# Gram in three parts with other products between, eleven one-hot tables, XT in pairs

## What was changed

Tables 8 and 7 are read as one-hot products ahead of the first tile too, so that nine tables are early, two late, and fifteen are gathered. The dense features move from slot 17 to slot 4, into the second group of transposes. XT keeps two neighbouring samples next to each other for each slot. The gram of the first three tiles is cut into three parts (12, 10 and 10 of 32 rounds), and between the parts stand the halves of the late one-hot product (first tile) or the second layer of the tile before (second and third tile). The last gram is whole and its code begins at an aligned address; the third tile's second and third layers and the last tile's dense product come before it. The early compares on VectorE read the ids where the DMA put them, with the row numbers in a PSUM bank, in place of a copy of the ids that ScalarE makes.

```diff
-PICKED = list(range(19, 26)) + [13, 12]
-FROM = [0] * 7 + [1, 2]
+PICKED = list(range(19, 26)) + [8, 7, 13, 12]
+FROM = [0] * 9 + [1, 2]
...
-DENSE_SLOT = G_TABLES
+DENSE_SLOT = 4
...
-GROUPS = [(0, 4), (4, 8), (8, 11), (11, 14), (14, 16), (16, 18)]
+GROUPS = [(0, 4), (4, 8), (8, 11), (11, 13), (13, 15), (15, 16)]
+DENSE_GROUP = 1
...
-        XT = sb("XT", [P, BATCH, SLOTS])
-        denseT = sb("denseT", [P, P])
+        XT = sb("XT", [P, BATCH // 2, SLOTS, 2])
+        denseT = sb("denseT", [P, 2, P])
...
+        row_ids = bank_gram[:, 0:CH]
...
+        def sample(b):
+            return XT[:, b // 2, :, b % 2]
...
+            def gram(t, first, end):
+                for i in range(first, end):
+                    for s in range(QUADS):
+                        b = t * P + s * ROWS + i
+                        last = nc.tensor.matmul(bank_gram[s * ROWS:s * ROWS + SLOTS, i * ROWS:i * ROWS + SLOTS],
+                                                sample(b), sample(b), start=True, stop=True)
+                if end == ROWS:
+                    last.then_inc(gram_ready, 1)
...
             def tile(t):
                 more = t + 1 < TILES
+                late = EARLY + t < OH_TABLES
+                if not more:
+                    nc.tensor.addr_align(256, max_nops=8)
                 pe.wait_ge(xt_ready[0], (t + 1) * (NG // 2))
                 pe.wait_ge(xt_ready[1], (t + 1) * (NG // 2))
                 pe.wait_ge(picked_out, OH_TABLES - gathered_late(t))
                 if t:
                     pe.wait_ge(gram_spread, 2 * t)
-                for i in range(P // QUADS):
...
-                last.then_inc(gram_ready, 1)
-                if t:
+                else:
+                    pe.wait_ge(pad_zeroed, 1)
+                    pe.wait_ge(dve_onehot, 2 * EARLY)
+                if t == 0:
+                    gram(t, 0, 12)
+                    pick_half(EARLY, 0)
+                    gram(t, 12, 22)
+                    pick_half(EARLY, 1)
+                    gram(t, 22, ROWS)
+                elif more:
+                    gram(t, 0, 12)
+                    wait_first_layer(t - 1)
+                    second_layer(t - 1, 0)
+                    gram(t, 12, 22)
+                    second_layer(t - 1, 1)
+                    gram(t, 22, ROWS)
                     third_layer(t - 1)
...
+                    if late:
+                        pick_rows(EARLY + t)
+                    else:
+                        dense_layer(t)
+                    transpose_group(t + 1, 0)
                 else:
-                    dense_layer(t, sums)
...
+                    gram(t, 0, ROWS)
+                    pe.wait_ge(y_ready, 1)
                 turn_pairs(t, 0)
...
                 if more:
                     transpose_group(t + 1, 3)
...
+                    transpose_group(t + 1, 4)
+                    if t == TILES - 2:
+                        wait_first_layer(t)
+                        second_layer(t, 0)
+                        second_layer(t, 1)
+                        third_layer(t)
+                        dense_layer(t + 1)
+                    transpose_group(t + 1, 5)
+                else:
...
-            after = {1: (0,), 2: (1,), 3: (2, 3), 4: (4, 5)}
+            after = {1: (0,), 2: (1,), 3: (2,), 4: (3,), 5: (4, 5)}
...
         @block.vector
             def compare(k):
-                dve.wait_ge(ids_spread, k + 1)
+                if k < EARLY:
+                    dve.wait_ge(ids_bc_loaded[k], 16)
+                else:
+                    dve.wait_ge(ids_spread, k - EARLY + 1)
...
-                ids = ids_bank(k)[0:P, cols].rearrange("p (a b) -> p a b", a=1)
+                ids = (bank_h2 if k >= EARLY else ids_bc[:, k % RING, :])[0:P, cols].rearrange("p (a b) -> p a b", a=1)
+                own = row_id if k >= EARLY else row_ids
...
             def lay_group(t, g):
                 lo, hi = GROUPS[g]
                 dve.wait_ge(transposed, t * NG + g + 1)
-                nc.vector.tensor_copy(XT[:, t * P:(t + 1) * P, lo:hi].rearrange("p b s -> p s b"),
-                                      bank_xt[0][:, 0:(hi - lo) * P].rearrange("p (s b) -> p s b", b=P)
+                nc.vector.tensor_copy(XT[:, t * P // 2:(t + 1) * P // 2, lo:hi, :].rearrange("p b s h -> p s b h"),
+                                      bank_xt[0][:, 0:(hi - lo) * P].rearrange("p (s b h) -> p s b h", b=P // 2, h=2)
                                       ).then_inc(xt_ready[0], 1)
...
-            after = {2: 0, 4: 2, 6: 4}
+            after = {2: 0, 4: 2, 7: 4}
...
         @block.scalar
             def spread_ids(k):
                 act.wait_ge(ids_bc_loaded[k], 16)
...
-                nc.scalar.copy(ids_bank(k)[0:P, columns(k)],
-                               ids_bc[0:P, k % RING, columns(k)]).then_inc(ids_spread, 1)
+                nc.scalar.copy(bank_h2[0:P, columns(k)], ids_bc[0:P, k % RING, columns(k)]).then_inc(ids_spread, 1)
...
             def take_picked(k):
                 act.wait_ge(picked, k + 1)
                 slot = OH_SLOT + oh_index(k)
-                nc.scalar.copy(XT[:, columns(k), slot:slot + 1].rearrange("p b s -> p s b"),
-                               bank_h1[k % 2][:, columns(k)].rearrange("p (s b) -> p s b", s=1)).then_inc(picked_out, 1)
+                nc.scalar.copy(XT[:, P * FROM[k] // 2:BATCH // 2, slot, :],
+                               bank_h1[k % 2][:, columns(k)].rearrange("p (b h) -> p b h", h=2)).then_inc(picked_out, 1)
...
             def tile(t):
...
-                if more:
+                if t + 1 < TILES - 1:
                     lay_group(t + 1, 5)
...
+                act.wait_ge(h2_sum, t * 2 + 1)
+                nc.scalar.activation(h2T[:, 0, :], h2_sums(t, 0), ACT.Relu, bias=b2_sb[:, 0:1]).then_inc(h2_act, 1)
+                if t == TILES - 2:
+                    act.wait_ge(y_sum, t + 1)
+                    nc.scalar.copy(y_row[:, 0:(t + 1) * P], bank_z[0:1, P:(t + 2) * P]).then_inc(y_ready, 1)
+                    lay_group(t + 1, 5)
...
-            spread_ids(0)
-            after = {3: 1, 4: 3, 6: 5}
+            after = {3: 1, 5: 3, 7: 5}
             for k in range(EARLY):
-                spread_ids(k + 1)
                 take_hi(k)
...
+            spread_ids(EARLY)
             take_hi(EARLY)
```

More of the change, by code:

```diff
@@ L73, in gathers @@
 def gathers(t, g):
-    tables = dict(enumerate(GATHERED))
+    tables = {slot + (slot >= DENSE_SLOT): f for slot, f in enumerate(GATHERED)}
     tables.update((OH_SLOT + oh_index(k), PICKED[k]) for k in range(EARLY, OH_TABLES))
@@ L265, in _, with pick_half @@
         def _(pe):
-            def pick_rows(k):
[L268 to L282, removed]
+            def pick_half(k, n):
+                if n == 0 and k >= 2:
+                    pe.wait_ge(picked_out, k - 1)
+                part = (tab_hi, tab_lo)[n]
+                pe.wait_ge((hi_ready, lo_ready)[n], k + 1)
+                for c in range(CH):
+                    if n == 0 and c == 0:
+                        pe.wait_ge(dve_onehot, 2 * k + 1)
+                    if n == 0 and c == DVE_CH // 2:
+                        pe.wait_ge(dve_onehot, 2 * k + 2)
+                    if n == 0 and c == DVE_CH:
+                        pe.wait_ge(act_onehot, k + 1)
+                    last = nc.tensor.matmul(bank_h1[k % 2][:, columns(k)], part[0:rows_of(c), k % RING, c, :],
+                                            onehot[0:rows_of(c), k % RING, c, columns(k)],
+                                            start=(n == 0 and c == 0), stop=(n == 1 and c == CH - 1))
+                if n == 1:
+                    last.then_inc(picked, 1)
+            def pick_rows(k):
+                pick_half(k, 0)
+                pick_half(k, 1)
             def transpose_group(t, g):
@@ L303, in turn_pairs, with sums, dense_layer @@
                                     pairs[:, q * Z_ROWS:(q + 1) * Z_ROWS], ident[:, :]).then_inc(z_ready, 1)
-            def dense_layer(t, sums):
+            def sums(m):
+                return bank_h1[m // 2][:, (m % 2) * P:(m % 2 + 1) * P]
+            def dense_layer(t):
                 pe.wait_ge(w1s_ready, 1)
-                if t:
-                    pe.wait_ge(h1_act, 2 * t)
-                    pe.wait_ge(h1_dve, 2 * t)
+                pe.wait_ge(picked_out, min(EARLY + t + 1, OH_TABLES))
@@ L311, in dense_layer @@
                 for m in range(M1):
-                    if m % 2 == 0 and EARLY + t < OH_TABLES:
-                        pe.wait_ge(picked_out, EARLY + t + (m // 2 == (EARLY + t) % 2))
-                    nc.tensor.matmul(sums[m], w1s_sb[:, m * P:(m + 1) * P], denseT[:, :],
+                    nc.tensor.matmul(sums(m), w1s_sb[:, m * P:(m + 1) * P], denseT[:, t % 2, :],
                                      start=(m % 2 == 0), stop=False, skip_group_check=True)
+            def gram(t, first, end):
[6 more added lines that the diff above has]
+                    last.then_inc(gram_ready, 1)
```

(81 more changed lines are left out.)

26 lines of the change are left out of this document (10 added, 16 removed).

## The computation

```python
e = stack([tbl_f[ids[:, f]] for f in range(26)], axis=1)      # 512 x 26 x 128
combined = concatenate([dense[:, None, :], e], axis=1)        # 512 x 27 x 128
interactions = einsum('bfd,bgd->bfg', combined, combined)     # the gram of each sample
z = concatenate([dense, interactions[:, TRIU_I, TRIU_J]], axis=1)
h = concatenate([z, dense], axis=1)                           # 512 x 607
h = maximum(h @ W_top1 + b_top1, 0)
h = maximum(h @ W_top2 + b_top2, 0)
y = h @ W_top3
```

## The kernel as it stood

| what | value |
|---|---|
| time, median of 3 runs | 121.55 us (120.54 to 123.13) |
| time of the profiled execution | 118.48 us |
| its span | 116.7 us |
| mean granted TensorE clock | 0.941 |
| TensorE busy | 87.0 us (75%), 1463 instructions |
| VectorE busy | 68.4 us (59%) |
| ScalarE busy | 62.1 us (53%) |
| GpSimd busy | 71.1 us (61%) |
| DMA read | 13.71 MB |
| chain that ended last | TensorE 41%, ScalarE 19%, issue 13%, DMA 13% |

### Its profile

How to read it: one execution, slowest core, us unless ns; L and a number is a source line. 1 busy time by engine, 2 the same in 40 slices (tenths; PEclk the granted TensorE clock), 3 DMA queues, 4 the chain that set the end, 5 groups by cost and what they waited for, 6 DMA issues and landing times.

```text
span 116.7 us, 3339 instructions
## 1 busy us (share of the span) xinstructions
PE 87.0 (75%) x1463; PEld 73.3 (63%) x1463; DVE 68.4 (59%) x74; ACT 62.1 (53%) x100; POOL 71.1 (61%) x78
## 2 busy tenths in 40 slices
PE   0005999988197987749998576999949995919893
PEld 0004788656185855639897464999737993818790
DVE  4079999999998895408744815735306942108321
ACT  5039999999989999700837900165300342300221
POOL 2177787777777777877777777767767762000000
PEclk9999999999999999999999955799995899995999
DMA  3899697999999992112112221212222211000000
GB/s 60 210 337 283 115 253 189 336 310 239 253 295 302 230 289 66 45 51 73 45 45 69 72 51 53 66 46 53 59 51 59 59 49 46 0 6 6 0 0 1
DMA packets 15161, 13.92 MB, mean 119 GB/s; under 512 B 2227, under 2 KB 12251, under 8 KB 15147
## 3 DMA queue, kind: packets, MB, share of 16 engines
q1 hardware_dynamic: 12731, 8.80, 28.9%
q0 software_dynamic: 2272, 4.66, 14.8%
q10 hardware_dynamic: 144, 0.26, 1.4%
HBM read 13.71 MB, written 0.00 MB: 117 GB/s over the span
## 4 chain that ended last, share of the span: by engine, by line
PE 41%; ACT 19%; issue 13%; DMA 13%; SPq 7%; DVE 6%; DVEq 0%
PE bank_gram L329 12%; DMA ids_bc<-in_ids_t 11%; ACT distance L507 5%; ACT tab_hi L502 5%; PE bank_xt L294 5%; PE bank_h1a L361 5%; PE bank_h1b L361 5%; ACT XT L517 4%; DVE Zd L441 3%; PE bank_z L373 3%; PE bank_h L373 3%; PE bank_h1a L279 3%; DMA emb<-in_tbl,ids_sb 2%; ACT bank_gram L496 2%; PE bank_h1a L315 2%
## 5 line engine op out<-in xcount | busy, mean ns | idle before, releaser
L259 POOL DMA_INDIRECT emb<-in_tbl,ids_sb x71 | 70.4, 991 | 25.2 <-issue 21.0
L419 DVE TENSOR_TENSOR onehot<-bank_gram,row_id 128x1536 fp32r<-128x1536 f32 x14 | 23.9, 1749 | 4.2 <-ACT bank_gram L496 4.2
L329 PE MATMUL bank_gram<-XT 128*27 128x27 f32 x1024 | 13.8, 199 | 11.1 <-issue 9.0
L329 PEld LDWEIGHTS bank_gram<-XT 128*27 128x27 f32 x1024 | 11.7, 110 | 13.6 <-issue 13.1
L279 PE MATMUL bank_h1a<-onehot,tab_hi 128*128 128x512 f32 (+3 forms) x40 | 12.3, 453 | 10.6 <-ACT tab_hi L502 10.0
L441 DVE STREAM_TRANSPOSE Zd<-bank_gram 128x864 f32<-128x864 f32 x4 | 7.5, 1870 | 18.9 <-PE bank_gram L329 13.8
L431 DVE COPY XT<-bank_xt 128x512 f32<-128x512 f32 (+2 forms) x12 | 11.0, 919 | 10.7 <-PE bank_xt L294 10.7
L279 PEld LDWEIGHTS bank_h1a<-onehot,tab_hi 128*128 128x128 f32 (+1 forms) x40 | 8.4, 242 | 13.2 <-issue 10.4
L294 PE MATMUL bank_xt<-ident,emb 128*128 128x128 f32 x75 | 12.4, 278 | 4.9 <-DMA emb<-in_tbl,ids_sb 4.9
L294 PEld LDWEIGHTS bank_xt<-ident,emb 128*128 128x128 f32 x75 | 9.1, 143 | 6.9 <-DMA emb<-in_tbl,ids_sb 5.8
L425 DVE TENSOR_TENSOR tab_lo<-tab,tab_hi 128x1024 fp32r<-128x1024 f32 x9 | 11.0, 1219 | 3.1 <-ACT tab_hi L502 3.1
(11 more groups left out here) (44 smaller groups left out, 117.6 us busy)
## 6 DMA issues: line engine op xcount, KB each, us to landing
tab<-in_tbl SPq DMA_DIRECT2D x9, 448.0 KB
ids_bc<-in_ids_t SPq DMA_DIRECT2D x8, 256.0 KB, 5.8
emb<-in_tbl,ids_sb POOLq DMA_INDIRECT x71, 3.4
w_sb<-in_w_pairs SPq DMA_DIRECT2D x1, 702.0 KB
w1d_sb<-in_w_dense SPq DMA_DIRECT2D x1, 512.0 KB, 8.0
w_sb<-in_w SPq DMA_DIRECT2D x1, 512.0 KB
tab<-in_tbl SPq DMA_DIRECT2D x9, 52.0 KB
ids_bc<-in_ids_t ACTq DMA_DIRECT2D x1, 256.0 KB, 5.1
```

The source lines that it names most:

```text
L259: pool.indirect_dma_start(out=emb[:, t % 2, slot, :], out_offset=None, in_=tables[f][:, :], in_offset=bass.IndirectOffsetOnAxis(ap=ids_sb[ ...
L329: last = nc.tensor.matmul(bank_gram[s * ROWS:s * ROWS + SLOTS, i * ROWS:i * ROWS + SLOTS], XT[:, t * P + b, :], XT[:, t * P + b, :], start ...
L419: nc.vector.tensor_tensor(onehot[0:P, k % RING, c:c + n, cols], ids.to_broadcast((P, n, size)), rows.to_broadcast((P, n, size)), ALU.is_eq ...
```

## On the chip

The edit cost 4.9% of the run time.

The changed kernel takes 124.25 us as a median of 4 runs (123.29 to 125.23); the kernel before took 121.05 us over its 4 runs (120.22 to 123.13). By these medians the change costs 2.6%. The measured ratio is 1.0494, with a 95% interval from 1.0331 to 1.0657: slower. Medians are over all runs of a kernel, while a ratio leaves disturbed runs out, so the two differ. The profiled execution took 124.3 us, its span is 122.5 us (116.7 before), and the mean granted clock 0.944 (0.941 before). The profiled execution of the kernel before took 118.48 us, less than any of its four timed runs, so the two profiles differ by more (5.8 us) than the medians do (3.2 us).

A forecast was written before the change was run, and what follows sets the result against it. ScalarE and VectorE were taken to set the pace before the first gram, TensorE after it, partly short of fetched instructions. Early stage +4.5 and tiles -7.3 us gave -2.8, rounded to -3: 118.5 us, range 114.5 to 123.0.

The forecast's parts named there:

- terms for the tiles: After the first gram begins: fetch -6.2, clock -2.0, gathers -1.3, uncovered transpose +1.2, ScalarE copy +0.8; sum given as -7.3 us.
- the early stage: Before the first gram: two more tables cost VectorE 9.4 us; 0.7, 3.0 and 1.2 given back; net +4.5 us.
- the term for the last tile: At the last gram: it now waits for a copy that ScalarE makes after y, +0.8 us (estimate).
- The clock step: In the tiles: shorter pauses should keep the clock, 0.82 in the second tile's 19.15 us, giving -2.0 us.
- The fetch step: In the grams: products between the parts give fetch time; 6.2 of 9.0 us idle put down to issue goes.
- The gathers: Eight gathers fewer let GpSimd run ahead; the last tile's wait for embeddings, 2.55 us, mostly covered already, goes: -1.3 us.
- The first tile: Behind the first gram the one-hot product no longer covers the 1.9 us transpose: +1.2 us.
- The way to the other side: Slower case: early stage grows by the full 9.4 us, half of the 9.0 us idle stays; about 124.5 us.

## Looking back

### Why the prediction was wrong

The forecast was 118.5 us, faster; measured were 124.25 us, slower, by 4.9% as a ratio and by 2.6% in the medians. The prediction's terms for the tiles add up to -7.5 us, not to the -7.3 it gives; with the +4.5 of the early stage that is -3.0, the forecast time.

**Main cause.** The change takes the third tile's third layer and the last tile's dense product from behind the last gram and puts them in front of it. Behind it they ran while VectorE spread the gram, which TensorE has to wait for anyway; in front they lengthen the path. With only these products put back, and the order of ScalarE's copies with them, the kernel took 0.9944 of the time before (0.9866 to 1.0021; 1.010 by the medians), where the change took 1.0494 (1.026); the stretch in front of the last gram shortened by 2.5 us and the one behind it by 2.2 us, 4.7 of the 5.8 us by which the profile had grown. The move alone, made to the kernel before, cost a ratio of 1.0286 (1.0161 to 1.0412). What makes up the difference between 1.0286 and 1.0494 was not separated.

**The step that failed** is the term for the last tile. The prediction put the change there at +0.8 us, for a copy that ScalarE now makes after y. It saw in the first tile that a product no longer covered VectorE's spreading, and did not ask the same of the last one. Measured, the two stretches on either side of the last gram (from the third gram's start to the last one's, and from there to the end) grew by 3.1 and 2.9 us, while the copy named cost little: TensorE idles 0.41 us directly ahead of the gram. Most of the second is clock. It fell to 0.50 in the wait of 2.17 us inside the gram and stayed there from 108 to 118 us, with TensorE idle for 2.35 and 0.58 us behind the gram; before the change it fell right after the same wait, but the products behind the gram kept TensorE busy and it was back at 1.00 by 109 us, some 3 us later. So the six first-layer groups of four products took 0.85 us each where they took 0.45 before, about 2.4 us. When 18 unused transposes filled the idle time behind the last gram, and 16 that behind the first, the clock was back at 1.00 from 111 us, the last stretch fell from 19.4 to 17.7 us and the ratio to 1.0213 (1.0049 to 1.0376). The Trainium skill, "TensorE: Matmul & The Clock Gate", Part 1 (The HAM clock gate), says that the clock is halved when the engine has been idle and restored when it is busy again; these traces agree, with 0.50 after the wait and 1.00 after the busy stretch.

**The clock step** failed with it: shorter pauses in the grams were to keep the clock and give 2.0 us back. The second tile's stretch did rise from 0.82 to 1.00, and with its fetch waits it gave 4.0 us; but the first fell from 1.00 to 0.91 (at full clock with 16 unused transposes in the idle time behind its gram) and the last from 0.90 to 0.74, and the mean stayed: 0.941 before, 0.944 after.

**The fetch step**, the gain from cutting the grams into parts, was mis-sized. Of 9.0 us of the grams' idle time in which nothing was awaited that the profile shows (read as waits for code) 6.2 were expected to go, and 3.6 went. Products between the parts did hide the waits in the first two tiles (0.5 us left, at the start of the second gram), less in the third (0.6 and 1.3 us), and the aligned last gram kept 3.0 us. With the alignment moved behind the waits that precede it, 2.6 us of waits remained, at other places. The Trainium skill, "Runtime: NRT & Kernel Launch", Instruction fetch mechanics, says that code is refilled in blocks of 256 instructions and that crossing into the next is mostly hidden. The block agrees: the aligned gram stops after 127 and after 255 matmuls, each with its weight load. The hiding does not hold here, with waits of up to 2.55 us before the change and 2.17 us after it, and the measurement decides.

**The early stage** came out a little cheaper than forecast: the first gram began 2.5 us later in the profile (2.9 to 3.9 in four other profiles with eleven tables) against 4.5 forecast. VectorE's first compare began 1.5 us earlier (0.7 estimated), and its waits and the lag between its last compare and the gram shrank by 3.9 us (3.0 estimated). Writing XT in pairs cut a copy of 512 columns on ScalarE from 1.2 to 0.65 us, and VectorE, busy 41.3 of 41.5 us, became the engine that sets this stage; the busy share of the DMA engines rose too, from 0.92 to 0.98. With nine tables again and all else changed, the first gram began 3.5 us earlier and the kernel was still slower, at 1.0319 (1.0245 to 1.0392): the last gram gained only 0.4 us of it.

**The gathers** went as forecast: TensorE no longer waits for embeddings of the last tile, where it had lost 1.3 us. **The first tile** was forecast at +1.2 us for the transpose that is no longer covered; its stretch grew by 1.3, although a wait of 1.46 us inside its gram went. So the number is right in part by luck: four product groups after 2.34 us of idle time ran at up to 0.85 us.

The way to the other side that the prediction named, 124.5 us, has the right time by another road: it took the early stage at 9.4 us and half of the fetch waits staying. The early stage cost 2.5 to 3.9; 5.4 of 9.0 us of the waits did stay. With the other terms left as they were, these two would have given about 125.2 us and not 124.5. That the time is near is luck: the two stretches around the last gram are not in it.

### What to carry to other kernels

Work that stands behind a result which another engine must first turn around was nearly free here; before moving such work, ask what TensorE will do in its place, and what clock it will find afterwards. Cut both traces where the same stage begins and compare stretch by stretch: here a gain of 4.0 us in one tile and a loss of 6.0 us around the last would have stayed unseen in a total of 5.8. A stage that ends earlier is worth only what still shows where the last stage begins.

### What the runs showed of the hardware that was not expected

In a run of very short products TensorE can stop where a block of 256 instructions ends, and where such a wait falls depends on all the code before it: with nine tables the second gram had two waits of 1.25 us that it did not have with eleven. Not every block brings a wait: after the change the first gram, with products between its parts, had none. Starting the last gram on a block did not shorten the sum much (3.0 and 2.6 us in the two placements).

The clock behind the last gram is a near thing. With the products put back, a wait of 2.46 us inside the gram and 0.87 and 0.78 us idle behind it left it at 1.00; with ten unused transposes there in their place, a wait of 2.73 us and 1.00 and 0.58 us idle ended at 0.50 from 110 to 115 us; with eighteen, the clock fell at a wait of 2.45 us already and came back. Waits of the same length thus ended either way. The kernel with the products put back ranged from 118.66 to 123.27 us over 12 runs; what that spread comes from is open.
